# Moving the copy of the transposed attention context from ScalarE to VectorE, with fewer waits for TensorE's transposes

### Which function is being tuned?

```
# attention with random features, per batch element and head (16 heads of 64)
q, k, v = x @ Wq.T + bq, x @ Wk.T + bk, x @ Wv.T + bv
alpha = softmax over (tokens, features) of (k @ W0 - 0.5*sum(k*k))
N = alpha^T v;   D = sum over tokens of alpha
phi = softmax(q @ W0)
ctx = (phi @ N) / (phi @ D + EPS)
x2 = layernorm(x + ctx @ Wo.T + bo)
# ffn: base projection plus one of 8 experts, chosen per batch element by the moments of x2
y  = (relu(x2 @ down_W[e].T + down_b[e]) @ up_W[e] + up_b[e]) @ conv_W[e].T + conv_b[e]
out = layernorm(x2 + x2 @ base_W.T + base_b + y)
```

### What does the change do?

The copy of the eight transposed blocks (128x1024, bf16, PSUM to SBUF) moves from ScalarE (`activation`, Identity) to VectorE (`tensor_copy`), at the same place of the program, and its readers wait on VectorE's semaphore. The transposes wait for ScalarE at the first block of each of the three groups, for the last scaled copy of the group, and no longer at each of the eight blocks.

```diff
         def p5_B_mm(lt):
             if lt - 1 in ctxt_ve:
-                wait("tensor", "sc", ctxt_ve[lt - 1])
+                wait("tensor", "ve", ctxt_ve[lt - 1])
             for c in range(C):
-                wait("tensor", "sc", num_sc[lt * C + c])
+                if c in (0, 3, 6):
+                    wait("tensor", "sc", num_grp[lt * 3 + (0, 3, 6).index(c)])
...
         def p5_B_evac(lt):
-            wait("scalar", "pe", trb_pe[lt])
+            wait("vector", "pe", trb_pe[lt])
             if lt - 2 in wo_pe:
-                wait("scalar", "pe", wo_pe[lt - 2])
-            ctxt_ve[lt] = emi("scalar", lambda sc,
+                wait("vector", "pe", wo_pe[lt - 2])
+            ctxt_ve[lt] = emi("vector", lambda v,
                               o=axD[:, AXD_CTXT + (lt % 2) * 1024:
                                     AXD_CTXT + (lt % 2) * 1024 + 1024],
-                              a=pbb[3][:, 0:1024]:
-                              sc.activation(o, a, AF.Identity, bias=0.0,
-                                            scale=1.0), "sc")
+                              a=pbb[3][:, 0:1024]: v.tensor_copy(o, a), "ve")
 
         def p5_C_mm(lt):
-            wait("tensor", "sc", ctxt_ve[lt])
+            wait("tensor", "ve", ctxt_ve[lt])
```

### What does the profiler show before the change?

How to read it: one execution, slowest core, us unless ns; L and a number is a source line. 1 busy time by engine, 2 the same in 40 slices (tenths; PEclk the granted TensorE clock), 3 DMA queues, 4 the chain that set the end, 5 groups by cost and what they waited for, 6 DMA issues and landing times.

```text
span 623.1 us, 8634 instructions; the slowest of 8 cores (608.3 to 623.1 us)
## 1 busy us (share of the span) xinstructions
PE 478.4 (77%) x2799; PEld 236.8 (38%) x2799; DVE 243.4 (39%) x622; ACT 247.9 (40%) x752; POOL 26.7 (4%) x54
## 2 busy tenths in 40 slices
PE   0689999998778767877679568596688658898984
PEld 0234444444444436656324234143343223333331
DVE  3000033335666563223203143343545771355553
ACT  0133310004655663343537174464657312333333
POOL 2020000000000000000201011011000000000000
PEclk9999999999999997785879698686988878999998
DMA  7659452007000007062599495664819000022222
GB/s 97 115 100 164 93 90 44 1 1 136 1 2 1 2 2 135 11 112 43 77 158 165 91 165 90 119 127 84 158 16 216 4 0 2 34 102 101 101 102 102
DMA packets 10429, 49.27 MB, mean 79 GB/s; under 512 B 1917, under 2 KB 3072, under 8 KB 7889
## 3 DMA queue, kind: packets, MB, share of 16 engines
q0 software_dynamic: 6864, 38.12, 36.0%
q1 hardware_dynamic: 3522, 10.60, 4.5%
HBM read 77.38 MB, written 9.45 MB: 139 GB/s over the span
## 4 chain that ended last, share of the span: by engine, by line
PE 49%; DMA 22%; DVE 11%; ACT 11%; issue 6%; POOL 1%; DVEq 0%; ACTq 0%; POOLq 0%
DMA scr<-wuaug 16%; PE pb L322 8%; PE pb L461 7%; PE pb L281 6%; PE pb L1035 5%; PE pb L356 4%; DMA axA<-xT 4%; ACT scr L392 2%; ACT scr L397 2%; PE pb L583 2%; PE pb L553 2%; PE pb L718 2%; DMA wg<-wk 2%; PE pb L415 1%; DVE scr L535 1%
## 5 line engine op out<-in xcount | busy, mean ns | idle before, releaser
L392 ACT ACTIVATE scr<-pb,mxb 128x64 bf16<-128x64 f32 x128 | 42.5, 332 | 94.7 <-DVE mxb L387 94.7
L281 PE MATMUL pb<-axA,wg 128*128 128x512 bf16 x224 | 55.9, 391 | 24.5 <-DMA axA<-xT 23.6
L461 PE MATMUL pb<-wg,scr 128*65 128x512 bf16 x112 | 41.8, 536 | 37.1 <-DMA scr<-wuaug 30.2
L718 PE MATMUL pb<-wg,axD 128*128 128x512 bf16 x256 | 63.6, 393 | 7.5 <-DVE iostg L735 6.5
L1035 PE MATMUL pb<-wg,axC 128*128 128x512 bf16 x240 | 56.7, 378 | 8.0 <-ACT iostg L1077 8.0
L356 PE MATMUL pb<-axA,wg 128*128 128x512 bf16 x224 | 53.6, 379 | 1.0 <-DVE axC L329 1.0
L322 PE MATMUL pb<-wg,axA 128*128 128x512 bf16 x224 | 53.6, 379 | 0.0
L669 ACT ACTIVATE axD<-pb,ddbuf 128x64 bf16<-128x64 f32 x128 | 47.2, 389 | 13.3 <-DVE ddbuf L658 12.8
L675 ACT ACTIVATE axD<-pb,ddbuf 128x64 bf16<-128x64 f32 x128 | 47.8, 397 | 0.0
L286 ACT ACTIVATE axD<-pb,smallsb 128x512 bf16<-128x512 f32 x32 | 22.0, 688 | 59.1 <-PE pb L278 59.1
L397 ACT ACTIVATE scr<-pb,mxb 128x64 bf16<-128x64 f32 x128 | 43.1, 337 | 0.0
(11 more groups left out here) (170 smaller groups left out, 748.5 us busy)
## 6 DMA issues: line engine op xcount, KB each, us to landing
wg<-wct POOLq DMA_DIRECT2D x8, 2048.0 KB, 15.9
out<-iostg SPq DMA_DIRECT2D x16, 512.0 KB, 2.6
axA<-xT POOLq DMA_DIRECT2D x4, 1024.0 KB, 13.1
wg<-wk POOLq DMA_DIRECT2D x2, 1024.0 KB, 10.7
wg<-wv POOLq DMA_DIRECT2D x1, 2048.0 KB, 27.8
wg<-wq POOLq DMA_DIRECT2D x1, 2048.0 KB, 14.6
wg<-wo POOLq DMA_DIRECT2D x1, 2048.0 KB, 15.6
xstg<-xtok POOLq DMA_DIRECT2D x8, 256.0 KB, 11.0
```

Source lines behind the costliest of these rows:

```text
L281: st=(kc == 0): t.matmul(o, a, b, start=st, stop=False))
L392: sc.activation(o, i_, AF.Exp, bias=b, scale=1.0))
L461: st=(kc == 0): t.matmul(o, a, b, start=st, stop=False))
L718: st=(kc == 0): t.matmul(o, a, b, start=st, stop=False))
```

### How fast was the old version?

| | before |
|---|---|
| median of 3 runs | 631.2 us (629.79 to 633.17) |
| the profiled execution | 624.67 us, span of its slowest core 623.1 us |
| spans of the 8 cores | 608.3 to 623.1 us |
| PE (TensorE) busy | 478.4 us (77%) |
| DVE (VectorE) busy | 243.4 us (39%) |
| ACT (ScalarE) busy | 247.9 us (40%) |
| chain that ended last, by engine | PE 49%, DMA 22%, DVE 11%, ACT 11%, issue 6% |
| of it the landing of scr<-wuaug | 16% |

### Did it help?

The kernel now needs 0.66% less time.

| | before | with the change |
|---|---|---|
| median of 42 runs | 629.85 us (624.67 to 644.21) | 626.15 us (619.32 to 647.45) |
| ratio | | 0.9934, 95% interval 0.9914 to 0.9953 |
| profiled execution, span of its slowest core | 624.67 us, 623.1 us | 628.43 us, 626.8 us |

The change makes the kernel faster by 0.66%: 4.2 us of 629.85, with 3.0 to 5.4 us by the interval. The medians are of all executions; the ratios and intervals leave out the slow ones, such as one of after with 647.45 us and a granted clock of 0.841 to 0.868 in four of its cores. The forecast of 629.0 us (2.2 us under 631.2) had the direction and the place, but about half of the size. The two profiled executions are single ones: that of before was the fastest of its 42, that of after lies above its median. Their spans therefore can't be compared, and stretches inside them only where all cores and other runs agree.

A forecast was written before the change was run, and what follows sets the result against it. Expert loads were taken to bound the token stage to about 457 us, then a VectorE-ScalarE loop. The loops' 2.7 us gain less a 0.5 us loss gave 2.2 us under 631.2: 629.0 us, range 625.8 to 632.2 us.

The forecast's parts named there:

- Three loops of 0.90 us, 2.7 us: After 457 us, three token steps (s = 13, 14, 15) each lose the context copy's 0.90 us on ScalarE: 2.7 us.
- On VectorE 0.68 us in idle time, and the last copy pays nothing: Copy costs 0.68 us on VectorE, inside its 3.42 us wait, adding nothing; moving the copy of s = 16 gains nothing.
- The forecast is 631.2 - 2.2 = 629.0 us: Whole kernel: 2.2 us faster than 631.2 us, giving 629.0 us.
- the 0.5 us: Estimated loss in the experts' multiplies, set against the 2.7 us gain of the loops: 0.5 us.
- Nothing for the steps between the experts: Token steps up to 457 us: ending sooner only lengthens TensorE's wait for the next expert's load, so no gain.
- The merged waits bring nothing: Transposes: dropped waits only remove checks for values reached long before, so no gain.
- Slower by over 0.5% 0.09: Whole kernel: chance of 0.09 that the change makes it slower by over 0.5%.

### Why was the prediction half right: the loops as forecast, the gain at the clock left out?

**The main cause.** Between the token steps TensorE multiplies the weights of one expert after the other, and each time it waits for their load. The gain lies behind the last expert's multiplies, where no load of weights sets the pace. There each step waited on ScalarE's list, and the copy stood in that list ahead of what VectorE was waiting for: moving it shortened three steps by 2.63 us. In the denser steps TensorE also stayed at its high clock where it had fallen to the low one, 1.23 us more (granted clock over tile 14's Wo multiplies: 0.69 to 0.75 in seven cores before, 1.00 in seven cores after); that the density is the reason is an association (below). With the copy on VectorE for the last four tiles alone the kernel had the ratio 0.9935 (0.9908 to 0.9961) to before; the whole change has 0.9934 (0.9914 to 0.9953), 4.2 us. With only the transposes' waits merged it had 1.0009. From ScalarE's last expert copy to the layernorm of the last tile it is 42.1 us before and 38.3 us after, mean of the eight cores; these 3.8 us (the free stretch, below) are the size of the gain. Broken down by the intervals between the layernorm instructions (VectorE's scalar_tensor_tensor, one per tile; us, mean of 8 cores):

| tiles with the copy on VectorE | to tile 10 | 10 to 11 | 11 to 12 | 12 to 13 | 13 to 14 | 14 to 15 | sum | cores with tile 14's Wo multiplies at the low clock |
|---|---|---|---|---|---|---|---|---|
| none (before) | 5.83 | 8.45 | 8.44 | 6.15 | 7.22 | 6.03 | 42.1 | 7 of 8 |
| all (the change) | 4.58 | 7.98 | 7.53 | 6.40 | 5.76 | 6.03 | 38.3 | 1 of 8 |
| 12 to 15 | 4.92 | 7.77 | 7.53 | 6.40 | 5.90 | 6.03 | 38.6 | 2 of 8 |
| 0 to 11 | 5.57 | 8.45 | 8.44 | 5.87 | 7.02 | 6.03 | 41.4 | 6 of 8 |
| 12 and 13 | 4.88 | 7.77 | 8.45 | 5.80 | 7.05 | 6.03 | 40.0 | 4 of 8 |
| 14 | 5.81 | 8.45 | 7.53 | 6.26 | 7.25 | 6.03 | 41.3 | 7 of 8 |

The last column has tile 14 alone. In the cores missing from it before (1), with tiles 0 to 11 moved (2) and with tile 14 moved (1), it was tile 13's Wo multiplies that ran at the low clock, so that one of the two tiles fell in all eight cores of these three kernels. With tiles 12 and 13, 12 to 15 or all moved no core had tile 13 there.

**"Three loops of 0.90 us, 2.7 us": right.** A step was a loop over two engines: VectorE's reciprocals release ScalarE's 16 scaled copies, then came the context copy, then the layernorm's two small activations, and VectorE waited 3.42 us for these with the rest of its step behind. The copy held 0.90 us of this loop, from its start to the next activation's. The first three intervals of the table fall by 1.25, 0.47 and 0.91 us, 2.63 us in all. Only the third shows the 0.90 us by itself; the first two share 1.72 us unevenly, as the step at the last expert's end is not a loop of this kind from its start. That it is the loop is shown by the kernel with one tile's copy moved: exactly its own interval fell, from 8.44 to 7.53 us. And with the copy left on ScalarE, but behind the small activations, the first whole interval fell as well, from 8.45 to 7.82 us, with the same work on ScalarE.

**"On VectorE 0.68 us in idle time, and the last copy pays nothing": right in the sum.** It takes 0.66 us, and VectorE's wait fell from 3.42 to 1.91 us: by the 0.90 us of the shorter loop and by 0.58 us, which is how much later the next VectorE instruction begins. In the last step with a copy, tile 15's, ScalarE has no scaled copies left, VectorE sets the pace, and there the copy is exposed: 6.40 us from tile 12 to 13, where the kernel with only tiles 12 and 13 moved has 5.80 us. Before, the same interval was 6.15 us, since the first residual add came 0.35 us late in all eight cores; the profile names no releaser for that (timeline of before, core 3), and its cause is open:

```profile
480.04 0.69 DVE L732 TENSOR_TENSOR iostg<-pb,xstg 128x512 f32<-128x512 f32 x1 [0.44 <-issue]
```

The next interval gives back what this one loses. In the cores where tile 14's Wo multiplies kept the high clock it was 5.84 us before and 5.61 us after, so the two intervals together are 11.99 and 12.01 us.

The measurement also favours VectorE for the copy itself: the same 128x1024 bf16 block from PSUM to SBUF took 1.15 us on ScalarE (before, core 3) and 0.66 us on VectorE (after, core 3).

**"The forecast is 631.2 - 2.2 = 629.0 us": the 0.5 us between the 2.7 us of the loops and these 2.2 us is the step that failed.** It was the author's estimate of a loss in the experts' multiplies, and no run shows this term. What the runs showed in its place: TensorE waited longer for the weights (22.9 us before, 31.3 us after, mean of the eight cores; with the waits for the same six experts that another instruction ended, 26.1 and 31.3 us), and their multiplies took about the same time. From the first to the last multiply the seven experts of this stage took 46.4 us in sum before and 46.9 us after, at a mean granted clock of 0.69 in both, in traces of one execution each. What moved was elsewhere, in the last large interval of the free stretch: 7.22 to 5.76 us. Of these 1.46 us the clock has 1.23 us: the mean stood 1.38 us above 5.84 us, the time of the one core that kept the high clock (and of the seven cores that kept it with tiles 0 to 11, 12 and 13, or 14 moved), and now stands 0.15 us above the 5.61 us of those that do. The view is TensorE's timeline of before, core 1 (start, us, instruction, idle before and releaser):

```profile
469.34 1.04 PE L692 MATMUL pb<-identb_s,axD 128*128 128x128 bf16 x7 [1.52 <-ACT lnst L756]
470.29 0.22 PE L689 MATMUL pb<-identb_s,axD 128*128 128x128 bf16 x1
471.70 3.35 PE L718 MATMUL pb<-wg,axD 128*128 128x512 bf16 x8 [1.20 <-DVE iostg L735]
474.99 0.38 PE L721 MATMUL pb<-rows3b,onesrow_s 1*128 1x512 bf16 x1
475.30 1.90 PE L718 MATMUL pb<-wg,axD 128*128 128x512 bf16 x8
```

The transposes (of tile 15) waited 1.52 us. The releaser is given as the activation L756, which is the one right behind the context copy L702 on ScalarE; by the program the transposes wait for tile 14's copy, which empties their PSUM bank. Then the Wo multiplies waited 1.20 us more for VectorE, and the first eight of them took 3.35 us where the next eight took 1.90 us. The windows of that core, with busy times and counts, then granted clock, DMA share and GB/s:

```profile
core 1: us, PE busy (x) PEld busy (x) DVE busy (x) ACT busy (x) POOL busy (x), PEclk, DMA share, GB/s
469.30:478.00 8.70, 7.46 (x34) 3.11 (x34) 5.12 (x11) 4.65 (x8) 0.00 (x0) 0.80 0.26 69
```

The granted clock was 0.80 there; over the first eight Wo multiplies alone (471.70 to 475.05 us) it was 0.55, over the next eight (475.30 to 477.20 us) 1.00. After the change, in core 0, timeline and windows:

```profile
478.52 0.22 PE L693 MATMUL pb<-identb_s,axD 128*128 128x128 bf16 x1 [0.18 <-ACT axD L675]
478.57 0.22 PE L690 MATMUL pb<-identb_s,axD 128*128 128x128 bf16 x1
480.84 1.67 PE L717 MATMUL pb<-wg,axD 128*128 128x512 bf16 x7 [2.05 <-ACT axA L770]
482.76 1.90 PE L717 MATMUL pb<-wg,axD 128*128 128x512 bf16 x8
...
474.00:483.00 9.00, 6.76 (x41) 2.97 (x41) 6.80 (x17) 5.29 (x20) 0.00 (x0) 1.00 0.89 199
```

One long idle stretch is left, the clock stays at 1.00 and both halves take the short time. The row shows 2.05 us of idle time because the record of the first of the eight multiplies is missing in this core; the cores that have all of them show 1.84 us. Over the cores, the Wo multiplies of tile 14 fell to the low clock in 7 of 8 before and in 1 of 8 after, and where they did, the stretch from the first to the last of them took 5.3 to 5.7 us and not 4.04 us. The clock has two levels in the rows, 1.00 above and 0.50 during one expert's multiplies (before, core 3), and no clock record of the eight traces shows another:

```profile
399.60:408.80 9.20, 8.26 (x29) 3.92 (x30) 0.42 (x3) 1.39 (x3) 0.53 (x2) 0.50 0.11 20
```

What exactly keeps the clock up is not settled. That the wait of the transposes just ahead is enough of a reason was tested and fell: with tile 14's copy alone on VectorE that wait was gone, but 7 of 8 cores still fell to the low clock. With the copies of tiles 12 and 13 moved, it was 4 of 8, though the transposes waited 1.54 us as before, and with all four 2 of 8. So the clock goes with how tightly the steps before are packed, those of tiles 12 and 13 above all, and not with one wait; this is an association in 6 traces of 8 cores each, and a chance part is in it, since cores of one execution differ.

**The sum.** Loops 2.63, clock 1.23, tile 15's copy, together with the late residual add that is gone, -0.02: 3.84 us in the free stretch. The forecast was 2.2 us, the 2.7 us of the loops less 0.5 us. These 0.5 us, which no run shows, and the 1.23 us of the clock, which the forecast had not, separate the two; the timed gain was 4.2 us (3.0 to 5.4). The forecast time, 629.0 us, started from a median of three runs, 631.2 us; the 42 runs gave 629.85 us, so 1.35 us of its distance to 626.15 us is the starting point and not the sum.

**"Nothing for the steps between the experts": neither confirmed nor refuted to the microsecond.** With the copy moved for tiles 0 to 11 alone the ratio was 0.9974 (0.9943 to 1.0005), between 3.6 us faster and 0.3 us slower. That the last four tiles alone reach the ratio of the whole change speaks for little or nothing there. So do TensorE's waits for the weights, mean of eight cores: 22.9 us before, 33.3 us with the copies of tiles 0 to 11 moved, 24.0 us with those of tiles 12 to 15. The stretch of the experts' loads was even longer in the profiles with the early tiles moved (from the first copy of the second expert to the last expert copy 155.5 and 156.2 us, against 151.3 before and 153.3 with the last four tiles alone); each is one execution, single cores range from 146 to 167 us, and the timed runs show no loss of that size.

**"The merged waits bring nothing": right**, ratio 1.0009 (0.9972 to 1.0045).

**"Slower by over 0.5% 0.09": it did not come.** The experts' multiplies had room for a loss: at the low clock throughout (granted clock 0.50) one expert took 8.06 us (before, core 3, from 399.67 us), so by estimate seven of these would take 56.4 us, and the seven took 46.4 and 46.9 us. The longer idle before them, 0.9 us more per load (26.1 and 31.3 us in six), left the granted clock in them where it was, 0.69. Why it did is open.

### What carries over to other kernels?

Where two engines hand work to and fro in each step, look for the instruction that stands in program order between a release and the next one without belonging to either, and price it from its start to the start of the next. Its worth is that times the number of steps in which nothing else (here the load of weights) sets the pace: here three of sixteen. And check the clock where TensorE's idle time shrinks, not only where it grows: in a stretch that is bound by other engines, the clock that stayed high in the denser steps gave 1.23 us beside the 2.63 us of the loops.

### What did the runs show of the hardware?

A PSUM to SBUF copy of 128x1024 bf16 cost 1.15 us on ScalarE (0.90 us to the next start) and 0.66 us on VectorE (0.58 us to the next start). TensorE fell to the low clock behind idle stretches that were each short, 1.52 and 1.20 us (core 1 before, granted clock 0.80), while in another execution (after) one of 1.84 us left it at 1.00 in seven of eight cores. The low clock cost 1.3 to 1.6 us per 16 Wo multiplies before (5.3 to 5.7 us where 4.04 us is the time at the high one), and 2.3 to 2.6 us in four cores with the copies of tiles 12 and 13 moved (8.15 to 8.44 us from tile 13 to 14 where the other four cores have 5.84 us). A longer idle time before the experts' multiplies (0.9 us more per load) did not lower their granted clock, 0.69 in both.
